# Softmax in two column halves, and a rotary sum formed in PSUM, in a two-layer perceiver block

### What is the reference?

```python
x = x + L0_xattn(layernorm(x), ctx)
x = x + L0_attn(layernorm(x), ...)       # first self attention: 16 heads of 8
x = x + L0_ffn(layernorm(x), ...)
x = x + L1_xattn(layernorm(x), ctx)
x = x + L1_attn(layernorm(x), ...)       # second self attention: 8 heads of 128
x = x + L1_ffn(layernorm(x), ...)

# first self attention, after its own rotation of q and k
scores = where(causal, q @ k.T / sqrt(8), lowest)
ex = exp(scores - max(scores))
o = (ex / (sum(ex) + 1e-8)) @ v

# second self attention
def rope(t):                             # each head of 128 in two halves of 64
    even, odd = split(t, 2, axis=-1)
    return concatenate([even * cos - odd * sin, even * sin + odd * cos])
s = rope(q) @ rope(k).T / 128 - 1e30 * (i < j)
r = softmax(s) @ v @ w_ao
```

### What was edited?

In the first self attention, scale and mask, maximum and subtraction run over 256 of the 512 columns and then over the other 256; ScalarE takes the exponential of each half with the first of two evictions between them, and TensorE transposes each half when its exponential is there. In the second self attention the separate adds are gone: VectorE writes the sine product of one half of each head with its sign turned (a scalar of -1), and TensorE forms the sum and the transpose at once, by two matmuls a head against the identity that accumulate in PSUM. The last four heads go to two banks, two heads each; ScalarE copies the first two of them and VectorE the last two. Four clock-keeping matmuls ahead of the transposes are gone.

```diff
 # GpSimd
-            gp.wait_ge(ready("rope1_mul"), 3)
-            for a, op in ((0, ALU.subtract), (1, ALU.add)):
-                t1, t2 = (of.rearrange("p (h a c) -> p h a c", h=H1, a=2)[:, 0:4, a, :] for of in (e_t1, e_t2))
-                gp.tensor_tensor(out=t1, in0=t1, in1=t2, op=op).then_inc(ready("rope1_first"), 1)
 # TensorE, first self attention
-            pe.wait_ge(ready("eb"), 1)
             for c in range(4):
+                if c % 2 == 0:
+                    pe.wait_ge(ready("self_exp"), c // 2 + 1)
                 mm = pe.transpose(PS[:, 3, c * 128:c * 128 + 128], b_s[:, c * 128:c * 128 + 128], ident)
 # TensorE, second self attention
-            keep_clock(4, 3)
             for n in range(2):
-                pe.wait_ge(ready("rope1" if n else "rope1_first"), 2)
+                pe.wait_ge(ready("rope1_mul"), 3 * n + 3)
                 for h in range(4 * n, 4 * n + 4):
-                    mm = pe.transpose(PS[:, 4 + n, (h % 4) * 128:(h % 4) * 128 + 128], e_r[:, h * 128:h * 128 + 128], ident)
-                mm.then_inc(ready("qkT1_ps"), 1)
+                    for first, of in ((True, e_t1), (False, e_t2)):
+                        mm = pe.matmul(PS[:, 7 if h >= 6 else 4 + n, (h % 4) * 128 % (512 >> n):(h % 4) * 128 % (512 >> n) + 128],
+                                       of[:, h * 128:h * 128 + 128], ident, start=first, stop=not first)
+                    if h in (3, 5, 7):
+                        mm.then_inc(ready("qkT1_ps"), 1)
             for h in range(H1):
                 if h % 4 == 0:
-                    pe.wait_ge(ready(f"qkT1_{h // 4}"), 1)
+                    pe.wait_ge(ready(f"qkT1_{h // 4}"), h // 4 + 1)
 # ScalarE, first self attention
-            fill("b3")
-            ac.wait_ge(ready("sb"), 1)
-            ac.activation(b_s, b_s, ACT.Exp).then_inc(ready("eb"), 1)
+            middle_parts(7)
+            for half in range(2):
+                ac.wait_ge(ready("self_scores"), half + 1)
+                c = slice(half * 256, half * 256 + 256)
+                ac.activation(b_s[:, c], b_s[:, c], ACT.Exp).then_inc(ready("self_exp"), 1)
+                fill("b3", slice(half, half + 1))
 # ScalarE, second self attention
+            ac.wait_ge(ready("qkT1_ps"), 2)
+            ac.activation(e_qkT[:, 4:6, :].rearrange("p h c -> p (h c)"), PS[:, 5, 0:256], ACT.Copy).then_inc(ready("qkT1_1"), 1)
 # VectorE, first self attention
-            ve.scalar_tensor_tensor(out=s3, in0=PS[:, 2, :].rearrange("p (h t) -> p h t", h=PAIRS), scalar=float(HD) ** -0.5,
-                                    in1=bcast(co("causal0"), PAIRS), op0=ALU.mult, op1=ALU.add).then_inc(chain, one())
-            settle()
-            ve.tensor_reduce(b_mx, s3, X, ALU.max).then_inc(chain, one())
-            settle()
-            ve.tensor_tensor(out=s3, in0=s3, in1=bcast(b_mx, T, inner=True), op=ALU.subtract).then_inc(ready("sb"), 1)
+            for half in range(2):
+                c, h = slice(half * 256, half * 256 + 256), slice(4 * half, 4 * half + 4)
+                ve.scalar_tensor_tensor(out=s3[:, h], in0=PS[:, 2, c].rearrange("p (h t) -> p h t", t=T), scalar=float(HD) ** -0.5,
+                                        in1=bcast(co("causal0"), 4), op0=ALU.mult, op1=ALU.add).then_inc(chain, one())
+                settle()
+                ve.tensor_reduce(b_mx[:, h], s3[:, h], X, ALU.max).then_inc(chain, one())
+                settle()
+                ve.tensor_tensor(out=s3[:, h], in0=s3[:, h], in1=bcast(b_mx[:, h], T, inner=True), op=ALU.subtract)\
+                    .then_inc(ready("self_scores"), 1)
 # VectorE, second self attention
-                for a in range(2):
-                    ve.tensor_tensor(out=t2[:, hs, a, :], in0=qkp[:, :, 1 - a, :], in1=bcast(co("sin1"), 4), op=ALU.mult)\
-                        .then_inc(ready("rope1_mul"), 1)
-            ve.wait_ge(ready("rope1_mul"), 6)
-            for a, op in ((0, ALU.subtract), (1, ALU.add)):
-                ve.tensor_tensor(out=t1[:, hs, a, :], in0=t1[:, hs, a, :], in1=t2[:, hs, a, :], op=op).then_inc(ready("rope1"), 1)
-            ve.wait_ge(ready("qkT1_ps"), 2)
-            ve.tensor_copy(e_qkT[:, 4:8, :].rearrange("p h c -> p (h c)"), PS[:, 5, :]).then_inc(ready("qkT1_1"), 1)
+                ve.scalar_tensor_tensor(out=t2[:, hs, 0, :], in0=qkp[:, :, 1, :], scalar=-1.0, in1=bcast(co("sin1"), 4),
+                                        op0=ALU.mult, op1=ALU.mult).then_inc(ready("rope1_mul"), 1)
+                ve.tensor_tensor(out=t2[:, hs, 1, :], in0=qkp[:, :, 0, :], in1=bcast(co("sin1"), 4), op=ALU.mult)\
+                    .then_inc(ready("rope1_mul"), 1)
+            ve.wait_ge(ready("qkT1_ps"), 3)
+            ve.tensor_copy(e_qkT[:, 6:8, :].rearrange("p h c -> p (h c)"), PS[:, 7, 0:256]).then_inc(ready("qkT1_1"), 1)
```

More of the change, by code:

```diff
@@ L234, in build @@
         WVO, e_t1, e_t2, e_vw = cut(1024, CN), cut(1024, CN), cut(1024, CN), cut(512, CN)
-        e_r = e_t1
         e_qkT = cut(1024, CN).rearrange("p (h c) -> p h c", h=H1)
@@ L912, in middle_parts, with fill @@
                     mids[0] += 1
-            def fill(slot):
-                for u in SLOT_UNITS[slot]:
+            def fill(slot, of=slice(None)):
+                for u in SLOT_UNITS[slot][of]:
                     kind, n = UNITS[u]
@@ L993, in _ @@
             ac.activation(e_qkT[:, 0:4, :].rearrange("p h c -> p (h c)"), PS[:, 4, :], ACT.Copy).then_inc(ready("qkT1_0"), 1)
-            ac.wait_ge(ready("s1"), 1)
-            ac.activation(e_s, e_s, ACT.Exp).then_inc(ready("e1"), 1)
+            ac.wait_ge(ready("qkT1_ps"), 2)
+            ac.activation(e_qkT[:, 4:6, :].rearrange("p h c -> p (h c)"), PS[:, 5, 0:256], ACT.Copy).then_inc(ready("qkT1_1"), 1)
+            ac.wait_ge(ready("self_scores"), 3)
+            ac.activation(e_s, e_s, ACT.Exp).then_inc(ready("self_exp"), 1)
             ac.wait_ge(ready("router_ps"), 1)
@@ L1355, in _ @@
             normalise(ve, 4)
-            t1, t2 = (a.rearrange("p (h a c) -> p h a c", h=H1, a=2) for a in (e_t1, e_t2))
+            t2 = e_t2.rearrange("p (h a c) -> p h a c", h=H1, a=2)
             for n in range(2):
@@ L1378, in _ @@
             settle()
-            ve.tensor_tensor(out=s3e, in0=s3e, in1=bcast(e_mx, T, inner=True), op=ALU.subtract).then_inc(ready("s1"), 1)
-            ve.wait_ge(ready("e1"), 1)
+            ve.tensor_tensor(out=s3e, in0=s3e, in1=bcast(e_mx, T, inner=True), op=ALU.subtract).then_inc(ready("self_scores"), 1)
+            ve.wait_ge(ready("self_exp"), 3)
             ve.tensor_reduce(e_sum, s3e, X, ALU.add).then_inc(chain, one())
```

### What does the profiler show before the change?

How to read it: one execution, slowest core, us unless ns; L and a number is a source line. 1 busy time by engine, 2 the same in 40 slices (tenths; PEclk the granted TensorE clock), 3 DMA queues, 4 the chain that set the end, 5 groups by cost and what they waited for, 6 DMA issues and landing times.

```text
span 196.5 us, 5444 instructions
## 1 busy us (share of the span) xinstructions
PE 183.3 (93%) x2252; PEld 118.6 (60%) x2252; DVE 134.1 (68%) x366; ACT 98.3 (50%) x205; POOL 26.2 (13%) x38
## 2 busy tenths in 40 slices
PE   7999998989989899999999999999998999979993
PEld 2456753334648678457777676866777756434372
DVE  1597457877655578798999989789993113855921
ACT  3245115554553356257575757466668642201940
POOL 2160013657542100000000000000000001201000
PEclk9999999999999999999999999999999999999999
DMA  6999999165986757777998369960000000000000
GB/s 207 418 328 290 339 450 424 52 189 217 202 319 160 264 146 224 201 191 181 408 201 199 96 168 301 422 267 0 3 5 0 3 3 0 0 3 0 0 0 10
DMA packets 15288, 33.84 MB, mean 172 GB/s; under 512 B 2064, under 2 KB 8528, under 8 KB 14481
## 3 DMA queue, kind: packets, MB, share of 16 engines
q1 hardware_dynamic: 15120, 33.37, 53.7%
q10 hardware_dynamic: 144, 0.13, 0.3%
HBM read 28.64 MB, written 4.85 MB: 170 GB/s over the span
## 4 chain that ended last, share of the span: by engine, by line
PE 69%; DVE 15%; issue 7%; ACT 6%; POOL 2%; POOLq 0%; DVEq 0%; ACTq 0%
PE PS L730 12%; PE PS L714 11%; PE PS L685 10%; PE PS L463 5%; PE PS L423 4%; PE PS L458 4%; DVE mx L1324 3%; PE PS L516 3%; PE PS L870 2%; DVE cols L1101 2%; ACT f L984 2%; PE PS L504 1%; ACT ctxN L1009 1%; DVE bias_tiles L1060 1%; PE PS L615 1%
## 5 line engine op out<-in xcount | busy, mean ns | idle before, releaser
L984 ACT ACTIVATE f<-PS 128x512 f32<-128x512 f32 (+1 forms) x104 | 52.3, 576 | 28.6 <-PE PS L714 27.6
L1324 DVE TENSOR_REDUCE mx<-PS 128x1 f32<-128x512 f32 (+1 forms) x104 | 62.5, 653 | 5.5 <-PE PS L685 4.2
L730 PE MATMUL PS<-f,v_ones 128*17 128x128 f32 x784 | 27.5, 274 | 0.1
L423 PE MATMUL PS<-zeros 128*128 128x512 bf16 x81 | 24.6, 414 | 1.1 <-POOL ones_row L349 1.1
L730 PEld LDWEIGHTS PS<-f,v_ones 128*17 128x17 f32 x784 | 20.2, 97 | 5.8 <-issue 3.1
L714 PE MATMUL PS<-q_stacked,k_parts 99*128 99x128 bf16 x196 | 18.9, 219 | 1.0 <-ACT f L984 1.0
L714 PE MATMUL PS<-q_stacked,ctxN 99*128 99x128 bf16 x196 | 19.5, 219 | 0.2 <-ACT f L984 0.2
L685 PE MATMUL PS<-k_parts,q_stacked 96*128 96x512 bf16 (+1 forms) x52 | 18.8, 370 | 0.0
L337 POOL TENSOR_TENSOR rstd<-vareps,first_sb 64x1 f32<-64x1 f32 x6 | 3.3, 545 | 116.5 <-DVE vareps L403 107.3
L685 PE MATMUL PS<-ctxN,q_stacked 96*128 96x512 bf16 (+1 forms) x52 | 18.0, 369 | 0.6 <-DVE mx L1324 0.2
L714 PEld LDWEIGHTS PS<-q_stacked,ctxN 99*128 99x128 bf16 x196 | 13.7, 97 | 6.1 <-issue 2.5
(11 more groups left out here) (289 smaller groups left out, 259.9 us busy)
## 6 DMA issues: line engine op xcount, KB each, us to landing
f<-f_dram SPq DMA_DIRECT2D x2, 2048.0 KB, 13.7
ctxT<-ctx_t_dram SPq DMA_DIRECT2D x5, 512.0 KB, 7.0
ctxN<-ctx_n_dram SPq DMA_DIRECT2D x5, 512.0 KB, 7.3
ctxT<-up_dram SPq DMA_DIRECT2D x2, 1024.0 KB, 7.9
scratch<-down_dram SPq DMA_DIRECT2D x2, 1024.0 KB, 9.4
k_rows<-k_parts SPq DMA_DIRECT2D x3, 640.0 KB, 6.2
k_parts<-k_rows SPq DMA_DIRECT2D x12, 144.0 KB
k_rows<-k_parts SPq DMA_DIRECT2D x3, 512.0 KB, 6.0
```

The costliest lines, as they stand in the source:

```text
L423: pe.matmul(PS[:, bank, :], zeros[:, :], zeros[:, :].unsqueeze(1).to_broadcast([128, 4, 128]), start=True, stop=True)
L730: mm = pe.matmul(PS[32 * i:32 * i + 17, 6 + hp % 2, 0:128], VX[:, 4 * g + i, hp, :], Pr[:, k % PROB_SLOTS, i * 128:i * 128 + 128], start=( ...
L984: ac.activation(Pr[:, k % PROB_SLOTS, 0:w], PS[:, MAX_BANKS + k % ST_BANKS, 0:w], ACT.Exp).then_inc(ready("probs"), 1)
L1324: ve.tensor_reduce(mx1[:, b, n:n + 1], PS[:, k % MAX_BANKS, 0:w], X, ALU.max).then_inc(ready("part_max"), 1)
```

### What were the times without the change?

| | us |
|---|---|
| device time, median of 3 runs | 199.52 |
| lowest and highest run | 197.89, 199.7 |
| profiled execution: its own time | 198.25 |
| profiled execution: span of the trace | 196.5 |
| TensorE matmul busy | 183.3 (93%) |
| VectorE busy | 134.1 (68%) |
| ScalarE busy | 98.3 (50%) |
| GpSimd busy | 26.2 (13%) |

### What happened to the run time?

New time over old: 1.0088, so slower.

| | before | after |
|---|---|---|
| device time, median of 18 runs each, us | 198.15 | 200.08 |
| lowest to highest | 197.73 to 200.0 | 199.9 to 200.73 |
| span of the profiled run | 196.5 | 198.5 |

The ratio is 1.0088, with a 95% interval of 1.0071 to 1.0105: the changed kernel is slower by about 1.7 us, where a loss of 0.3 us was forecast. The two medians stand 1.93 us apart, a ratio of 1.0097, which lies in that interval too. The granted TensorE clock was 0.997 of full speed in the trace after and 1.0 before. It fell only behind TensorE's last matmul (0.76 between 196.0 and 198.5 us, where no matmul ran) and was 1.0 in fourteen of the eighteen runs of the changed kernel, which took 199.9 to 200.44 us, so the clock explains nothing.

A forecast was written before the change was run, and what follows sets the result against it. The prediction took the order within short dependent chains across VectorE, ScalarE and TensorE, not any engine's load, to set the time. It summed 199.5 - 0.5 + 0.8 = 199.8 us, range 197.9 to 200.6.

The forecast's parts named there:

- within 1%: Whole kernel: the changed time stays within 1% of the time before, chance 0.87.
- The first self attention, 0.5 us to be gained: First self attention: halved softmax ops let exponential, transposes and copy start sooner, taking 0.5 us off the chain.
- The failed step: First self attention: VectorE's six 256-column ops, about 0.45 us each from 39.13 us, end near 41.85 instead of 41.27.
- The rest of that chain: First self attention: exponential's second half ends near 42.3, two transposes remain, copy starts near 42.9 instead of 43.41 us.
- The gain or loss is kept up to the cross attention: Behind the first self attention: what follows waits for its residual, so the 0.5 us gain was expected to be kept.
- The second self attention, 0.8 us lost: Second self attention: longer TensorE work delays the scores' mask from 172.65 to near 173.4 us, 0.8 us lost.
- The mis-sized term: Second self attention: sixteen matmul records a half at 0.11 us each, 1.8 us a half, hold TensorE until 172.05.
- the shared copies cannot repair this: Second self attention: the eviction split and shorter copies cannot recover the 0.8 us, since TensorE is the limit.
- The rival named for a faster kernel: Second self attention: identity matmuls run at the transposes' price, second half ready near 171.3, kernel about 198.1 us.

### Why the range held and the sum did not

**The cause.** The kernel became 1.7 us slower (ratio 1.0088, interval 1.0071 to 1.0105) by two losses of about equal size. In the first self attention, halving the softmax moved VectorE's subtraction of the maximum, an op with both inputs in SBUF, under a run of GpSimd subtractions that also read SBUF, and it took 2.08 us instead of 0.42, ending 0.28 us behind that run. With GpSimd alone held back until both halves were subtracted, the op took 0.42 us and the stretch from the scale-and-mask op at the softmax's head to the copy of the transposed exponentials fell from 5.22 to 3.57 us (4.28 before the change). In the second, forming the rotary sum on TensorE put 3.84 us of matmuls in line where 1.28 us of transposes in two blocks had been. The block began 1.30 us sooner, since the separate adds ahead of it were gone, but ended 1.26 us later, and the shared copies behind it took back 0.28: 0.99 us lost. With one product of the two left out the block shortened by 1.61 us and the attention by 1.60.

**The forecast time** of 199.8 us, range 197.9 to 200.6, held 200.08 us, but by luck. The sum behind it, 0.3 us slower by 0.5 gained in the first self attention and 0.8 lost in the second, did not hold: the first term had the wrong sign. The sum started from 199.5 us, the median of three runs, and eighteen runs of the same kernel have their median at 198.15. That start was 1.4 us too high and made up for most of the missing loss; from 198.15 the same sum gives 198.45, 1.6 us short. The loss stayed within 1%, as was held most likely, but near the edge: the interval reaches 1.05%.

**The first self attention, 0.5 us to be gained: wrong, 0.94 lost.** The failed step is the one by which VectorE's six ops of 256 columns take 0.45 us each and end near 41.85 us. Five of the six took 0.41 or 0.42 us; the third took 2.08. The price of 0.42 us came from the second self attention, where GpSimd was idle, and what GpSimd would run beside the moved op was left out of the sum. The trace before had the rows to see it: GpSimd ran three ops from 37.34 to 40.72, and the old subtraction began at 40.58, in the last 0.14 us of them. The halved one comes 0.91 us behind the scale op (40.22 and 39.31 after) where the old came 1.45 behind, and so it starts in the midst of GpSimd's third op. The trace before had the wait itself, too: at 12.69 us a VectorE addition with two SBUF inputs and a single column took 0.57 us beside a GpSimd op, and the same line's addition took 0.16 at 16.87 with GpSimd idle. The second fault is that ScalarE now makes one middle part earlier: it released GpSimd's fourth op directly behind the third, and VectorE waited through that too. With that one line put back, and the halving kept, the op took 0.96 us and ended 0.28 us behind three GpSimd ops, exactly as it ended 0.28 behind four in the changed kernel. The Trainium skill's page "SBUF — State Buffer", section "Who interferes with whom", has it that a VectorE instruction with two SBUF inputs contends with a GpSimd instruction that reads SBUF. The trace agrees: the scale op (one input in PSUM) and the maximum (one input) of the same half took 0.42 us each under the same GpSimd run.

**The rest of that chain: right.** With GpSimd held back the pipeline of exponential, two transposes and copy did what was forecast, and more: 0.71 us gained up to the copy against the 0.5 named. But 0.14 us of it went again behind the copy (4.07 us to the next residual before, 4.21 with GpSimd held back). One VectorE op carries all of that, the addition of 1e-8 in the normalisation, with 0.36 us instead of 0.22. So 0.57 us were gained up to the residual.

**The gain or loss is kept up to the cross attention: right.** From the residual behind the first self attention to the next one took 16.60 us in both kernels, and to the one behind the second cross attention 115.67 us before and 115.59 after. With the first attention's change alone the whole kernel measured 199.72 us, ratio 1.0057 (1.0030 to 1.0084): the loss reaches the end.

**The second self attention, 0.8 us lost: right in mechanism, 0.2 short.** It lost 0.99 us in the trace, and the change there alone measured 199.11 us, ratio 1.0038 (1.0015 to 1.0060). The mis-sized term is TensorE's block, priced at sixteen records a half and 0.11 us a record, to hold TensorE from about 168.5 us to 172.05 in the times of the trace before. The 32 records measured 3.84 us, 0.12 each with the last one's tail. In those same times (the trace after runs 1.04 us behind there) the block went from 168.57 to 172.41, the last copy began at 172.45, and the mask behind the scores at 173.64, where 173.4 was forecast. That the shared copies cannot repair this holds too: done alone, over the old adds and transposes, they shortened the attention from 14.55 to 14.27 us in one trace; the sum on TensorE cost 1.27 against that.

**The rival named for a faster kernel**, identity matmuls at the transposes' price, did not come about: the eight transposes were eight records before, the eight sums are 32.

### What carries over to other kernels?

Before a VectorE op with two SBUF inputs is moved or split, look at what GpSimd runs at its new place. Here the wait lasted to the end of GpSimd's run of ops, 0.54 us with three ops in it and 1.66 with four, and a step moved forward on a third engine had added the fourth. A sum folded into f32 identity matmuls takes an add off VectorE or GpSimd but multiplies TensorE's records, here by four against plain transposes, and here TensorE's block was what the copies waited for. The two parts that gained by themselves, the halving with GpSimd held back (0.57 us to the residual) and the shared copies (0.28 us), were not run together. Take the time of before from enough runs: three gave 199.52 us where eighteen gave 198.15. Split a change by stage and compare stretches between two events, since a sum of small terms can land in the range while one term has the wrong sign.

### What did the runs show of the hardware that was not expected?

A blocked VectorE op does not always get in when the GpSimd op it ran into ends. In the changed kernel the subtraction began at 40.22 us; GpSimd's op of that moment was followed by another, and VectorE's op ended only behind that one:

```profile
39.76 1.15 POOL L344 TENSOR_TENSOR k_parts<-bias_tiles,k_parts 128x512 bf16<-128x512 f32 x1
40.87 1.15 POOL L344 TENSOR_TENSOR k_parts<-bias_tiles,k_parts 128x512 bf16<-128x512 f32 x1
```

But in the kernel before, a 64-column multiplication with two SBUF inputs did get in between two such ops, and took 0.52 us:

```profile
45.72 1.15 POOL L345 TENSOR_TENSOR k_parts<-bias_tiles,k_parts 128x512 bf16<-128x512 f32 x1
...
46.44 0.52 DVE L1222 TENSOR_TENSOR scratch<-scratch 128x64 f32<-128x64 f32 x1
...
46.83 1.16 POOL L345 TENSOR_TENSOR k_parts<-bias_tiles,k_parts 128x512 bf16<-128x512 f32 x1
```

It ended at 46.96, 0.13 us behind the change of ops and over a microsecond ahead of the end of the run. The two ops differ in size and in when they began, 0.65 and 0.39 us ahead of the next GpSimd op. Which of these decides was not tried and stays open.

GpSimd's own ops kept their pace throughout: 1.15 or 1.16 us each, with VectorE waiting beside them and without.

A VectorE op with a single SBUF tensor as input can wait as well. In the kernel before, a layernorm's subtraction and scaling (L407) began 0.07 us after a GpSimd op, took 1.17 us and ended 0.09 us after that op; the same line took 0.34 us at 164.80 with GpSimd idle:

```profile
31.86 1.15 POOL L345 TENSOR_TENSOR k_parts<-bias_tiles,k_parts 128x512 bf16<-128x512 f32 x1
...
31.93 1.17 DVE L407 TENSOR_SCALAR xn<-x,meanvar,rstd 64x128 f32<-64x128 f32 x1 [0.73 <-POOL rstd L337]
```

The addition of 1e-8 over 64 columns is of the same kind. It ran beside GpSimd before the change and with GpSimd held back, and ended 0.10 us behind the start of GpSimd's next op both times. Before, it began 0.12 us ahead of that start (45.60 and 45.72) and took 0.22 us; with GpSimd held back it began 0.26 us ahead of it (45.53 and 45.79) and took 0.36.
